# First layer norm taken apart: statistics in the tokenizer stage, scaling on ScalarE, VectorE and GpSimd inside the projection stage, edge tables summed between projection chunks

## The chip, the cores and the metric

The kernel runs on one core of one Trainium2 chip. The time is the device time of one launch in microseconds (us). Engines are named as in the profile: PE (TensorE), DVE (VectorE), ACT (ScalarE), POOL (GpSimd), SP (SyncE, used here for DMA issue). They run their own instruction streams and meet only through semaphores.

## What is computed

A convolution-like tokenizer makes 3136 tokens of width 64 from each of 4 images; 32 text tokens are appended, which gives 3168 tokens a batch entry. Then come two transformer-like layers:

```
h = tokenizer(x);  h = concat([h, txt], axis=1)          # [4, 3168, 64]
h = h + L0_attn(layernorm(h), edge_index, ...)           # <- the norm and the attention touched here
h = h + L0_ffn(layernorm(h), ...)                        # 16 experts, top 2
h = h + L1_attn(layernorm(h), ...)                       # masked attention over all tokens
h = h + L1_ffn(layernorm(h), ...)                        # 8 experts, top 2
def layernorm(x): return (x - mean(x)) / sqrt(var(x) + 1e-5)      # over the 64 channels
```

L0_attn has 8 heads of width 8 and a mask that is open on the diagonal and at 16384 random edges. All edges have both ends below 512, so only the first 512 tokens of a batch entry attend to others ("near" tokens); each of the rest attends to itself alone, so its output is one product with Wv Wo ("far" tokens). The kernel checks this at run time with a flag any_far and takes the near branch for this input.

## The kernel before, in words

Tokens lie 128 to a partition row: T = 100 tiles of 128x64, TPB = 25 tiles for each of B = 4 batch entries, in the SBUF tensor H. The program is a row of stages. Each engine ends a stage with `stage_end` (L175 holds its drain): it drains, adds one to a semaphore and waits until all five engines have done so.

**Stage 1** loads and sorts weights. **Stage 2** is the tokenizer: 28 chunks (7 for each image). PE makes a first product (L550), gate logits (L561), a last product (L571) and transposes of finished tokens (L582); ACT applies ReLU (L604) and the sigmoid (L615); DVE multiplies gates with image taps (L648, five a chunk), adds a bias (L626, `store`) and copies transposed tokens into H (L636, `into_tokens`, four chunks behind). POOL meanwhile issues 128 indirect DMAs (L518) that scatter ones into four edge tables in DRAM, and at the end waits for all of them.

**Stage 3** is the first norm. SP loads the four 1 MB edge tables into SBUF (L812). DVE takes statistics tile by tile with bn_stats (L757) and six small instructions for each batch entry (L759 to L765), ACT takes the square root (L797), DVE the reciprocal and the shift (L770, L771). ACT scales batches 0 to 2 with one Identity instruction a tile (L807), DVE scales batch 3 (L791). Between them DVE sums the edge tables with three additions of 128x2048 (L785) and thresholds them into the mask (L787). POOL and PE have nothing to do.

**Stage 4** starts with a load of any_far into a register and a branch. In the near branch the 100 normed tiles in Y are taken in 16 chunks, four a batch entry: (4, 8, 8, 5) tiles; the first of each four is the near one. For a chunk PE transposes (L1452) into banks 0 and 1, ACT copies the transposes to SBUF (L1602), and PE multiplies: for a near chunk first the q and k products (L1467), then v (L1476). ACT turns the q and k products into qf and, for k, qhi (L1583, L1590, `project`); DVE writes v into vx (L1688) or adds a far product to Y in place (L1693), and one chunk after each near chunk it runs `combine`: two casts (L1658) and four scalar_tensor_tensor (L1662), each of the latter reading two SBUF tensors. PE's products of chunk c wait for DVE's use of chunk c-2's (semaphore out_used >= c-1), and ACT's `project` of a batch waits for the `combine` of the batch before (comb_set), as both use the same four qf tiles. PE transposes chunk c+1 ahead of the products of c. POOL first sets the mask's diagonal (four affine_selects, L818), then writes constants into vx (L1416, L1418). After the 16 chunks come 64 units of scores: PE multiplies (L1497), adds the mask (L1500), DVE takes a maximum (L1701), ACT the exponential (L1614). The first scores wait for all chunks, all combines and the finished mask. POOL adds a bias to the far rows of Y (L1424) and later applies norms in fp32 tensor_tensor instructions of 128x1344 (L1437 to L1442).

The second feed-forward, attention and feed-forward stages follow; nothing in them is touched but the stage numbers.

Of the kernel before, what the change touches and what calls it, by code (L numbers as in the profile page):

```python
# [58 lines left out]
def build(nc, I, out):  # L59
# [42 lines left out]
    with ExitStack() as ctx:  # L102
# [45 lines left out]
        any_far = sb("any_far", [1, 1], I32)  # L148

        stage_done = sem("stage_done")  # L150
        stored = sem("stored")
        STAGES = 7
# [10 lines left out]
        ln_pool = sem("ln_pool")  # L163

# [145 lines left out]
        def late_loads(e):  # L310
# [7 lines left out]
            for b in range(B):  # L318
                load(H[IMG % P:IMG % P + TXT, b * TPB + TPB - 1, :], I["txt"][b])
# [153 lines left out]
        h1 = [sb(f"h1_{b}", [P, HALF], F32, ctx_t) for b in range(2)]  # L473
        NG = 3
# [123 lines left out]

        def tok_scalar(e):
# [7 lines left out]
            for c in range(NC):  # L607
                if c + 1 < NC:
                    relu(c + 1)
                for g in range(G5):  # L610
                    k = c * G5 + g
                    e.wait_ge(t_logit, k + 1)
                    if k >= NG:
                        e.wait_ge(t_gated, k + 1 - NG)
                    e.activation(gate[k % NG][:, :].rearrange("p (h w) -> p h w", w=HALF),  # L615
                                 tok_slot(SLOT["gate", k])[:, :, 0:HALF], ACT.Sigmoid, bias=bcol("tok_b2", g)).then_inc(t_gate, 1)

        def tok_vector(e):
# [19 lines left out]

            e.wait_ge(tok_zeroed, UB)
            for c in range(NC):  # L640
# [26 lines left out]
        stat = sb("stat", [P, 4, T])  # L667
        ctx_n = ExitStack()
        squares = [sb(f"squares{j}", [P, TPB, D], F32, ctx_n) for j in range(2)]
# [70 lines left out]

        ctx_n = ExitStack()
        cells = [sb(f"edge_cells{w}", [P, TPC, BANK], F32, ctx_n) for w in range(WAYS)]
        n_st = [sb(f"n0_stats{j}", [P, TPB, 6], F32, ctx_n) for j in range(2)]
        n_mom = [sb(f"n0_moments{j}", [P, 5, TPB], F32, ctx_n) for j in range(B)]
        ctx_n.close()
        n_var = sem("n0_var")
        n_std = sem("n0_std")
        n_set = sem("n0_set")
        n_dve = sem("n0_dve")

        def norm0_vector(e):
            ch = Chain(e, n_dve)

            def moments(b):
                st, m = n_st[b % 2], n_mom[b]
                for t in range(TPB):
                    a = e.bn_stats(st[:, t, :], H[:, b * TPB + t, :])  # L757
                ch.link(a)
                ch.mark(e.tensor_tensor(m[:, 0, :], st[:, :, 1], st[:, :, 4], ALU.add))  # L759
                ch.mark(e.tensor_tensor(m[:, 1, :], st[:, :, 1], st[:, :, 4], ALU.subtract))  # L760
                ch.link(e.tensor_tensor(m[:, 2, :], st[:, :, 2], st[:, :, 5], ALU.add))
                ch.link(e.scalar_tensor_tensor(out=m[:, 1, :], in0=m[:, 1, :], scalar=D / 4.0, in1=m[:, 1, :],
                                               op0=ALU.mult, op1=ALU.mult))
                ch.link(e.tensor_tensor(m[:, 2, :], m[:, 2, :], m[:, 1, :], ALU.add))
                e.tensor_scalar(m[:, 3, :], m[:, 2, :], 1.0 / D, LN_EPS, ALU.mult, ALU.add).then_inc(n_var, 1)  # L765

            def inverse(b):
                m = n_mom[b]
                e.wait_ge(n_std, b + 1)
                ch.link(e.reciprocal(m[:, 3, :], m[:, 3, :]))  # L770
                e.scalar_tensor_tensor(out=m[:, 4, :], in0=m[:, 0, :], scalar=-0.5, in1=m[:, 3, :],  # L771
                                       op0=ALU.mult, op1=ALU.mult).then_inc(n_set, 1)

            moments(0)
            for b in range(1, B):
                moments(b)
                inverse(b - 1)
            inverse(B - 1)
            total = cells[0][:, :, :]
            for w in range(1, WAYS):  # L780
                e.wait_ge(cells_loaded[w - 1], 16)
                e.wait_ge(cells_loaded[w], 16)
                if w >= 2:
                    e.wait_ge(cells_added, w - 1)
                e.tensor_tensor(total, total, cells[w][:, :, :], ALU.add).then_inc(cells_added, 1)  # L785
            e.wait_ge(cells_added, WAYS - 1)
            e.tensor_scalar(mask0[:, :, :], total, 0.5, MASKED, ALU.is_lt, ALU.mult).then_inc(mask_thresholded, 1)  # L787
            e.wait_ge(n_set, B)
            b = B - 1
            for t in range(TPB):  # L790
                e.tensor_scalar(Y[:, b * TPB + t, :], H[:, b * TPB + t, :], n_mom[b][:, 3, t:t + 1], n_mom[b][:, 4, t:t + 1],  # L791
                                ALU.mult, ALU.add)

        def norm0_scalar(e):
            def deviation(b):
                e.wait_ge(n_var, b + 1)
                e.activation(n_mom[b][:, 3, :], n_mom[b][:, 3, :], ACT.Sqrt).then_inc(n_std, 1)  # L797

            deviation(0)
            for b in range(B - 1):  # L800
# [1677 lines left out]
```

## Time and profile before

| what | us |
|---|---|
| median of three runs | 1781.99 (1778.42 to 1782.19) |
| the profiled execution's own time | 1780.95 |
| its span, first to last instruction | 1779.1 |
| tokenizer ends, norm stage starts | 249.9 |
| norm stage ends, projections start | 295.1 |
| first scores | 333.5 |

The profiled execution lies within 1.1 us of the median. The table's last three lines are read from the instructions in order of time. Over the whole span PE is busy 85%, DVE 67%, ACT 59% and POOL 41%, but the stages differ, so the shares say little of this change; what counts is the stretch from 240 to 340 us.

### The profile page before, as it was taken

The page shows a single profiled execution, that of the slowest core. Times are in us where ns is not written, and L with a number is a line of the kernel's source. Part 1 is how long each engine was busy: PE and PEld are TensorE (multiplying, and loading weights), DVE is VectorE, ACT ScalarE, POOL GpSimd, SP SyncE. Part 2 cuts the span into 40 slices and gives each one's busy share as a digit, 9 for nine tenths or more (in the row PEclk, how much of TensorE's full clock was granted, in tenths as well). Part 3 has the DMA queues.
Part 4 walks back from the last instruction along what each step waited for, and adds up shares of the span by engine and source line. Part 5 has one row for each costly group of instructions (what it writes and reads, how often), then busy time and mean ns, then how long its engine had stood idle before and what let it go on. Part 6 is the DMA issues. An engine that isn't in the chain of part 4 may idle for free. (4 is left out here: it accounts for less than half of the span.)

```text
span 1779.1 us, 24785 instructions
## 1 busy us (share of the span) xinstructions
PE 1513.1 (85%) x8256; PEld 666.6 (37%) x8256; DVE 1191.6 (67%) x2555; ACT 1046.9 (59%) x1827; POOL 737.8 (41%) x771
## 2 busy tenths in 40 slices
PE   0999943888862999999999597998989889599998
PEld 0666632555541333333333252333333233333333
DVE  4455565788856577877877555666666666588885
ACT  0444435676651577777777424545655555588875
POOL 2666741537223555565566201211221112255655
PEclk9999976999995999999999798989999999799999
DMA  9544020000001755555555000000000000265665
GB/s 233 99 77 78 2 95 1 0 1 1 1 1 33 174 132 121 128 137 120 129 136 140 4 1 1 1 1 1 1 1 1 0 1 1 59 139 115 132 138 117
DMA packets 92179, 113.64 MB, mean 64 GB/s; under 512 B 42808, under 2 KB 48656, under 8 KB 90768
## 3 DMA queue, kind: packets, MB, share of 16 engines
q1 hardware_dynamic: 84664, 107.14, 27.5%
q10 hardware_dynamic: 3288, 4.80, 0.9%
q8 instruction: 69, 1.13, 0.3%
q0 software_dynamic: 4096, 0.07, 0.2%
q14 instruction: 62, 0.51, 0.1%
HBM read 92.92 MB, written 8.78 MB: 57 GB/s over the span
## 5 line engine op out<-in xcount | busy, mean ns | idle before, releaser
L1293 POOL TENSOR_TENSOR f_total<-f_total,f_term 128x512 f32<-128x512 f32 (+1 forms) x286 | 360.2, 1259 | 290.9 <-DVE f_term L1265 275.7
L1118 ACT ACTIVATE f_hid<-bank,bias 128x1024 f32<-128x1024 f32 (+1 forms) x312 | 326.1, 1075 | 87.8 <-PE bank L967 85.8
L967 PE MATMUL bank<-f_XT,f_w 64*128 64x512 f32 (+1 forms) x1248 | 313.2, 613 | 14.0 <-ACT f_hid L1118 14.0
L2337 DVE TENSOR_REDUCE a_nm<-bank 128x1 f32<-128x1024 f32 (+5 forms) x204 | 206.1, 1023 | 141.6 <-PE bank L2163 76.3
L2250 ACT ACTIVATE a_prb<-bank,a_nm 128x1024 f32<-128x1024 f32 (+5 forms) x204 | 194.5, 955 | 172.0 <-DVE a_nm L2337 171.2
L979 PE MATMUL bank<-f_hid,f_w 128*64 128x512 f32 (+1 forms) x1248 | 292.5, 590 | 0.2 <-DVE f_term L1265 0.2
L1265 DVE SCALAR_TENSOR_TENSOR f_term<-bank,bias,f_wb 128x512 f32<-128x512 f32 (+1 forms) x286 | 205.7, 725 | 110.3 <-PE bank L979 95.9
L2163 PE MATMUL bank<-a_QT,a_KT 64*128 64x512 f32 (+4 forms) x848 | 213.1, 576 | 40.9 <-ACT a_prb L2250 38.8
L2101 POOL TENSOR_SCALAR a_vs<-Y,a_fc,a_tot 128x64 f32<-128x64 f32 x192 | 72.6, 393 | 325.7 <-DVE a_tot L2303 319.5
L2185 PE MATMUL bank<-a_prb,a_vs 128*64 128x512 f32 (+4 forms) x848 | 184.3, 541 | 0.9 <-POOL a_vs L2101 0.9
L967 PEld LDWEIGHTS bank<-f_XT,f_w 64*128 64x128 f32 x1248 | 104.4, 187 | 159.4 <-ACT f_hid L1118 78.4
L518 POOL DMA_INDIRECT edge_cells_dram<-edge_one,edge_cell x128 | 137.7, 1076 | 61.9 <-issue 34.5
L979 PEld LDWEIGHTS bank<-f_hid,f_w 128*64 128x64 f32 x1248 | 76.0, 136 | 197.2 <-issue 159.6
L2163 PEld LDWEIGHTS bank<-a_QT,a_KT 64*128 64x128 f32 x848 | 71.1, 192 | 162.9 <-ACT a_prb L2250 138.6
L648 DVE TENSOR_TENSOR gated<-gate,img_col 128x448 f32<-128x448 f32 x112 | 64.8, 620 | 69.8 <-ACT gate L615 69.8
L1614 ACT ACTIVATE a_prob<-bank,a_nmax 128x512 f32<-128x512 f32 x128 | 80.9, 686 | 36.5 <-DVE a_nmax L1701 35.4
L2185 PEld LDWEIGHTS bank<-a_prb,a_vs 128*64 128x64 f32 x848 | 56.5, 138 | 98.1 <-issue 72.4
L1701 DVE TENSOR_REDUCE a_nmax<-bank 128x2 f32<-128x1024 f32 x64 | 77.9, 1218 | 17.9 <-PE bank L1500 17.3
L1509 PE MATMUL bank<-ident,a_prob 128*128 128x128 f32 x512 | 75.4, 288 | 16.5 <-ACT a_prob L1614 14.4
L615 ACT ACTIVATE gate<-bank,bias 128x448 f32<-128x448 f32 x140 | 76.6, 638 | 5.9 <-PE bank L561 2.4
L1509 PEld LDWEIGHTS bank<-ident,a_prob 128*128 128x128 f32 x512 | 64.2, 149 | 34.5 <-ACT a_prob L1614 20.3
L604 ACT ACTIVATE h<-bank,bias 128x224 f32<-128x224 f32 x28 | 12.5, 447 | 102.5 <-PE bank L550 102.5
(288 smaller groups left out, 2121.5 us busy)
## 6 DMA issues: line engine op xcount, KB each, us to landing
f_wb<-f_gates_dram SPq DMA_DIRECT2D x156, 512.0 KB, 6.5
edge_cells_dram<-blank ACTq DMA_DIRECT2D x4, 1024.0 KB, 10.2
edge_cells<-edge_cells_dram SPq DMA_DIRECT2D x4, 1024.0 KB, 9.0
img_row<-img_col SPq DMA_DIRECT2D x4, 841.0 KB, 12.6
img_col<-img_col SPq DMA_DIRECT2D x4, 840.8 KB, 9.0
img_row<-img_col SPq DMA_DIRECT2D x4, 826.5 KB, 16.3
img_col<-in_x_dram SPq DMA_DIRECT2D x4, 784.0 KB, 8.2
out_dram<-H SPq DMA_DIRECT2D x9, 256.0 KB, 10.3
```

The lines of the kernel that those rows point to most:

```text
L518: e.indirect_dma_start(out=cells_dram[w][:, :], out_offset=bass.IndirectOffsetOnAxis(ap=edge_cell[:, j:j + 1], axis=0), in_=edge_one[:, :] ...
L967: mm = e.matmul(hidden_bank[n % 2][:, h, 0:w], w1[h * D:(h + 1) * D, x, :], XT[h * D:(h + 1) * D, s * BANK:s * BANK + w], start=True, stop ...
L979: mm = e.matmul(out_bank[n % YB][h * D:(h + 1) * D, 0:w], w2[:, x, :], hid[n % HR][:, h, 0:w], start=True, stop=True, skip_group_check=True)
L1118: e.activation(hid[n % HR][:, :, 0:w], hidden_bank[n % 2][:, :, 0:w], func, bias=bcol(name + "_b1", x)).then_inc(S["act_done"], 1)
L1265: e.scalar_tensor_tensor(out=dst[:, 0:w], in0=out_bank[n % YB][:, 0:w], scalar=bcol(name + "_b2", x), in1=wb[n // QUAD % WB_SLOTS][:, x % ...
L1293: e.tensor_tensor(total[s % 2][:, 0:w], total[s % 2][:, 0:w], term[k % TR][:, 0:w], ALU.add).then_inc(S["summed"], 1)
L1509: mm = e.transpose(bank[4 + i][:, k * P:(k + 1) * P], prob[(2 * u + i) % PR][:, k * P:(k + 1) * P], ident[:, :])
L1614: e.activation(prob[n % PR][:, :], bank[2 * (u % 2) + i][:, :], ACT.Exp, bias=nmax[:, n:n + 1]).then_inc(G["exp_ready"], 1)
L2163: mm = e.matmul(score_bank(u)[:, h, 0:ws[h]], KT[h * D:(h + 1) * D, t, :], QT[h * D:(h + 1) * D, c:c + ws[h]], start=True, stop=not diag, ...
L2185: mm = e.matmul(bank[4 + s][h * D:(h + 1) * D, 0:ws[h]], vs[u % VR][:, :], prb[u % R][:, h, 0:ws[h]], start=(j == 0), stop=(j == TPB - 1), ...
L2250: e.activation(p, src, ACT.Exp, bias=nm[t % RT][:, s:s + 1], accum_out=sm[t % RT][:, s:s + 1]).then_inc(Z["exp_ready"], 1)
L2337: e.tensor_reduce(nm[t % RT][:, s:s + 1], src, axes, ALU.max, negate=True).then_inc(Z["max_ready"], 1)
```

## The change

The norm's stage goes away (STAGES 7 to 6). Its work is spread out:

- **Statistics in the tokenizer.** After each `into_tokens`, DVE runs bn_stats on the tiles of the copy before (`stats`), and at the end of a batch entry the six small instructions. ACT takes one square root for batches 0 to 2 after its last sigmoid; DVE makes their factors near the end of the stage. The statistics of batch 3 end with the stage.
- **Scaling in the projection stage.** ACT takes the square root of batch 3, then scales the first 12 tiles of batch 0; DVE scales its other 13 tiles and makes the factors of batch 3; POOL, after its constants and after DVE's 13 tiles, scales batches 1 to 3 with two tensor_tensor instructions each, of 128x1600. PE waits before it transposes a chunk (`normed`).
- **Edge tables.** SP loads them at the start of the projection stage. DVE adds them (`edges`) ahead of chunks 11, 12 and 13 and thresholds ahead of chunk 14. The mask's diagonal on POOL moves behind the scaling.
- Buffers, semaphores and the other branch (far) follow; `stat` shares space now.

```
+        def n0_deviation(e, lo, hi):
+            e.wait_ge(n_var, hi)
+            v = n_fac[:, 0, lo * TPB:hi * TPB]
+            e.activation(v, v, ACT.Sqrt).then_inc(n_std, 1)
+        def n0_factors(e, ch, lo, hi, k):
+            inv, shift = n_fac[:, 0, lo * TPB:hi * TPB], n_fac[:, 1, lo * TPB:hi * TPB]
+            e.wait_ge(n_std, k)
+            ch.link(e.reciprocal(inv, inv))
+            e.scalar_tensor_tensor(out=shift, in0=shift, scalar=-0.5, in1=inv, op0=ALU.mult, op1=ALU.mult).then_inc(n_set, 1)
@@ tok_scalar, after the last sigmoid
+            n0_deviation(e, 0, B - 1)
@@ tok_vector
+            def stats(n):
+                b, r = divmod(n, TGROUPS)
+                e.wait_ge(t_inH, n + 1)
+                if n == TGROUPS - 1:
+                    e.wait_ge(txt_loaded, 16 * B)
+                for t in range(r * TPC, min((r + 1) * TPC, TPB)):
+                    last = e.bn_stats(n_st[:, t, :], H[:, b * TPB + t, :])
+                if r == TGROUPS - 1:
+                    ch.link(last)
...
                 if c >= TLAG:
                     into_tokens(c - TLAG)
+                if c > TLAG:
+                    stats(c - TLAG - 1)
...
             for n in range(NC - TLAG, NC):
                 into_tokens(n)
+                stats(n - 1)
+            n0_factors(e, ch, 0, B - 1, 1)
+            stats(NC - 1)
@@ near branch
         def near_gpsimd(e):
-            diagonal_gpsimd(e)
             for b in range(B):
                 e.memset(vx[b][:, :, :, :], 0.0).then_inc(G["vx_set"], 1)
                 e.wait_ge(G["vx_set"], 2 * b + 1)
                 e.memset(vx[b][:, :, :, DH:DH + 1], 1.0).then_inc(G["vx_set"], 1)
+            e.wait_ge(G["y_dve"], DVE_TILES)
+            for b in range(1, B):
+                e.wait_ge(n_set, 1 if b < B - 1 else 2)
+                e.tensor_tensor(rows_of(Y, b), rows_of(H, b), fac_over_d(0, b), ALU.mult).then_inc(G["y_pool"], 1)
+                e.wait_ge(G["y_pool"], 2 * b - 1)
+                e.tensor_tensor(rows_of(Y, b), rows_of(Y, b), fac_over_d(1, b), ALU.add).then_inc(G["y_pool"], 1)
+            diagonal_gpsimd(e)
@@ near_scalar, ahead of the chunks (ACT_TILES = 12)
+            n0_deviation(e, B - 1, B)
+            e.wait_ge(n_set, 1)
+            for t in range(ACT_TILES):
+                e.activation(Y[:, t, :], H[:, t, :], ACT.Identity, bias=n_fac[:, 1, t:t + 1], scale=n_fac[:, 0, t:t + 1]
+                             ).then_inc(G["y_act"], 1)
@@ near_vector
+            e.wait_ge(n_set, 1)
+            for t in range(ACT_TILES, TPB):
+                e.tensor_scalar(Y[:, t, :], H[:, t, :], n_fac[:, 0, t:t + 1], n_fac[:, 1, t:t + 1], ALU.mult, ALU.add
+                                ).then_inc(G["y_dve"], 1)
+            n0_factors(e, Chain(e, n_dve, tok_links), B - 1, B, 2)
             for c in range(NCHUNK):
                 b, t, n = CHUNKS[c]
+                if 1 <= c - EDGES_AT <= WAYS:      # EDGES_AT = 10, WAYS = 4
+                    edges(c - EDGES_AT)
                 e.wait_ge(G["out_ready"], c + 1)
@@ every engine
-            stage_end(e, 3)
```

## Rows read from the trace of the kernel before

**Rows 1.** Busy time by stretch: window, length, engines, PEclk, DMA share, GB/s.
```profile
200.00:240.00 40.00, 38.89 (x353) 26.62 (x351) 24.34 (x48) 18.62 (x35) 31.03 (x30) 1.00 0.02 2
250.00:295.00 45.00, 0.00 (x0) 0.00 (x0) 31.85 (x161) 26.91 (x80) 0.00 (x0) 0.50 0.26 94
263.00:265.00 2.00, 0.00 (x0) 0.00 (x0) 1.93 (x15) 2.00 (x8) 0.00 (x0) 0.50 0.01 4
337.00:340.00 3.00, 2.87 (x11) 1.96 (x12) 1.07 (x1) 1.45 (x4) 3.00 (x2) 0.50 0.00 0
```
**Rows 2.** Instructions in order of time, end of the tokenizer: start, us, engine, line.
```profile
242.46 1.27 DVE L636 COPY H<-bank 128x256 f32<-128x256 f32 x4
246.07 0.97 POOL L518 DMA_INDIRECT edge_cells_dram<-edge_one,edge_cell  x1 [0.31 <-issue]
249.88 3.27 DVE L757 BATCH_NORM_STATS2 n_stats<-H 128x6 f32<-128x64 f32 x25 [6.15 <-POOLq L175]
254.07 0.18 DVE L765 TENSOR_SCALAR n_moments<-n_moments 128x25 f32<-128x25 f32 x1
```
**Rows 3.** The same view, the norm stage.
```profile
259.01 8.39 ACT L807 ACTIVATE Y<-H,n_moments 128x64 f32<-128x64 f32 x25 [0.22 <-DVE n_moments L771]
280.36 7.14 DVE L785 TENSOR_TENSOR edge_cells<-edge_cells 128x2048 f32<-128x2048 f32 x3
287.54 1.23 DVE L787 TENSOR_SCALAR mask<-edge_cells 128x2048 bf16<-128x2048 f32 x1
288.68 5.65 DVE L791 TENSOR_SCALAR Y<-H,n_moments 128x64 f32<-128x64 f32 x25
295.07 2.65 POOL L818 TENSOR_SCALAR_AFFINE_SELECT mask<-mask 128x512 bf16<-128x512 bf16 x4 [48.03 <-SPq L175]
295.10 1.54 PE L1452 MATMUL bank<-ident,Y 128*128 128x128 f32 x6 [51.76 <-SPq L175]
```
**Rows 4.** The same view, one tokenizer chunk in the steady part.
```profile
180.58 1.70 DVE L648 TENSOR_TENSOR gated<-gate,img_col 128x448 f32<-128x448 f32 x3 [2.29 <-ACT gate L615]
180.79 1.26 POOL L518 DMA_INDIRECT edge_cells_dram<-edge_one,edge_cell  x1 [0.30 <-issue]
184.39 0.91 DVE L626 TENSOR_SCALAR tokT<-bank,bias 64x224 f32<-64x224 f32 x2 [0.59 <-PE bank L571]
```
**Rows 5.** The same view, the first projection chunks.
```profile
296.56 3.17 PE L1467 MATMUL bank<-a_XT,a_qk_rep 64*128 64x256 f32 x16
297.67 0.95 POOL L1416 MEMSET a_vx<- 128x1024 f32 x1
302.34 0.42 DVE L1658 CAST a_qhi<-a_qf 128x512 fp32r<-128x512 f32 x1
302.80 0.75 DVE L1662 SCALAR_TENSOR_TENSOR a_q<-a_qhi,a_lo_neg,a_qf 128x512 fp32r<-128x512 f32 x1
304.77 0.38 PE L1452 MATMUL bank<-ident,Y 128*128 128x128 f32 x2
308.40 0.71 PE L1476 MATMUL bank<-a_wv_bd,a_XT 128*128 128x128 f32 x4
```
**Rows 6.** The view of one line, a POOL operation: ns min/median/max.
```profile
L1437 POOL TENSOR_TENSOR Y<-Y,far_norm_moments x4: 2434/2438/2444, 390.2 to 430.6; 128x1344 f32<-128x1344 f32 x4
```
**Rows 7.** In order of time, DVE and POOL during the scores.
```profile
409.55 3.05 POOL L1442 TENSOR_TENSOR H<-H,Y 128x1344 f32<-128x1344 f32 x1
410.73 1.97 DVE L1388 TENSOR_TENSOR far_norm_moments<-far_norm_stats 128x42 f32<-128x42 f32 x1
412.61 0.23 DVE L1389 TENSOR_TENSOR far_norm_moments<-far_norm_stats 128x42 f32<-128x42 f32 x1
```
**Rows 8.** In order of time, the end of the projections.
```profile
323.40 1.07 DVE L1693 TENSOR_TENSOR Y<-Y,bank 128x512 f32<-128x512 f32 x2
332.14 1.08 DVE L1693 TENSOR_TENSOR Y<-Y,bank 128x512 f32<-128x512 f32 x2
333.48 0.50 PE L1497 MATMUL bank<-a_k,a_q 32*128 32x512 f32 x2 [1.51 <-DVE Y L1693]
```

More of the change, by code:

```diff
@@ L163, in build @@
         ln_pool = sem("ln_pool")
+        txt_loaded = sem("txt_loaded")
+        n_var = sem("n0_var")
+        n_std = sem("n0_std")
+        n_set = sem("n0_set")
+        n_dve = sem("n0_dve")
         def W(name, i=0, n=P):
@@ L751, in norm0_vector @@
[L751 to L800, printed above, removed]
-                if b < B - 2:
-                    deviation(b + 1)
-                e.wait_ge(n_set, b + 1)
-                for t in range(TPB):
-                    if b == B - 2 and t == TPB // 2:
-                        deviation(B - 1)
-                    e.activation(Y[:, b * TPB + t, :], H[:, b * TPB + t, :], ACT.Identity, bias=n_mom[b][:, 4, t:t + 1],
-                                 scale=n_mom[b][:, 3, t:t + 1])
@@ L1346, in build @@
         qhi = [sb(f"a0_qhi{j}", [P, BANK], F32R, ctx_p) for j in range(2 * SETS)]
+        cells = [sb(f"edge_cells{w}", [P, TPC, BANK], F32, ctx_p) for w in range(WAYS - 1)] + [cell_last]
         ctx_p.close()
@@ L1354, in build @@
                    "s_ready max_ready exp_ready p_turned p_copied_a p_copied_v attended o_copied o_turned r_ready att_ready "
[L1355 to L1356 removed]
+                   "att_turned att_copied w_ready w_added far_biased "
+                   "y_act y_dve y_pool")
+        mid_sems = [sem(f"mid_{j}") for j in range(32)]
         far_stage = sem("far_stage")
@@ L1411, in add_beta, with fac_over_d, normed, near_sync @@
             e.wait_ge(ln_beta, B)
+        ACT_TILES = 12
+        DVE_TILES = TPB - ACT_TILES
+        EDGES_AT = 10
+        def fac_over_d(row, b):
+            return n_fac[:, row, b * TPB:(b + 1) * TPB].unsqueeze(2).broadcast_to([P, TPB, D])
+        def normed(e, c):
+            b, t, n = CHUNKS[c]
+            if b > 0:
+                e.wait_ge(G["y_pool"], 2 * b)
+            elif t + n <= ACT_TILES:
+                e.wait_ge(G["y_act"], t + n)
+            else:
+                e.wait_ge(G["y_dve"], t + n - ACT_TILES)
+        def near_sync(e):
+            for w in range(WAYS):
+                e.dma_start(cells[w][:, :, :], cells_dram[w][:, :].rearrange("(t p k) o -> p t (k o)", p=P, k=BANK)
+                            ).then_inc(cells_loaded[w], 16)
         def near_gpsimd(e):
-            diagonal_gpsimd(e)
             for b in range(B):
@@ L1981, in far_vector, with norm0_far_scalar, norm0_far_vector, near_only @@
             e.wait_ge(FS["zeroed"], TPB + (1 + START))
-        def near_or_far(e, near, far_, norm1=None, norm2=None):
+        def norm0_far_scalar(e):
+            n0_deviation(e, B - 1, B)
+            e.wait_ge(n_set, 2)
+            for t in range(T):
+                e.activation(Y[:, t, :], H[:, t, :], ACT.Identity, bias=n_fac[:, 1, t:t + 1], scale=n_fac[:, 0, t:t + 1])
+        def norm0_far_vector(e):
+            n0_factors(e, Chain(e, n_dve, 6 * B + 1), B - 1, B, 2)
+        def near_only(e, near):
+            beyond = e.value_load(any_far[0:1, 0:1])
+            with e.If(beyond <= 0):
+                near(e)
+        def near_or_far(e, near, far_, norm0=None, norm1=None, norm2=None):
             beyond = e.value_load(any_far[0:1, 0:1])
@@ L2361, in _ @@
             stage_end(e, 2)
-            norm0_sync(e)
-            for stage in range(3, 5):
-                stage_end(e, stage)
+            near_only(e, near_sync)
+            stage_end(e, 3)
             f0["c_sync"](e, None)
-            for stage in range(5, 7):
+            for stage in range(4, 6):
                 stage_end(e, stage)
```

90 lines of the change are left out of this document (49 added, 41 removed).

## The prediction, made before the changed kernel was run

> **What bounds the kernel now.** I read the view of cores first (one core, span 1779.1 us, mean clock 0.943), then the busy time by stretch. From 200 to 240 us PE is busy 38.89 of 40 us: PE sets the tokenizer's pace. From 250 to 295 us PE and POOL do nothing while DVE works 31.85 and ACT 26.91 us of 45 [rows 1]: the norm is a stage of its own, and all of it is on the path. Next I read the instructions in order of time around both ends of that stretch. DVE is through with the tokenizer at 242.46 + 1.27 = 243.73, but its next instruction starts at 249.88, released by POOL's queue: the last scatter ends at 247.04 and POOL then waits for its DMAs. So POOL ends the tokenizer, 6.15 us behind DVE [rows 2]. The norm stage runs from 249.88 to 295.07, 45.2 us, first along ACT's scaling, then along the edge sums (7.14), the threshold (1.23) and DVE's scaling (5.65) [rows 3]. The first scores are at 333.48, released by DVE's last addition to Y [rows 8]. I follow the change from one landmark to the next: stage start, first q/k products (296.56), a later batch's products, first scores. Behind the scores nothing changes.
>
> **Statistics in the tokenizer: nothing.** A tile's bn_stats costs 3.27/25 = 0.131 us [rows 2], four tiles 0.52 us a chunk; the six small instructions take 254.25 - 253.15 = 1.1 us, once an image. They stand before DVE's `store`, ahead of which DVE is idle 0.59 us, and before the next multiplications, ahead of which it is idle 2.29 us [rows 4]: 0.52, or 0.13 + 1.1 = 1.3 at an image's end, fits into 2.88. `store`'s reader on PE is the next chunk's last product, behind a whole phase of gates, so a store late by 0.8 us delays nothing. Without this cover it would be 13 + 4 x 1.1 = 17.5 us. At the end there is a tail: 243.73 + 4 x 0.52 for tiles, some 0.8 for the factors of 75 columns (an estimate from 25-column instructions), 0.2 + 1.1 for the last tile and batch 3's moments: 247.9. POOL releases the stage at 249.88, so 2 us are to spare. ACT's square root and its table load follow the last sigmoid, when ACT is idle anyway. POOL's scatters take 1.26 us instead of 0.97 beside DVE's multiplications, which read two SBUF tensors [rows 2, 4]. If bn_stats did the same, 0.3 us on every second scatter or so during 13 us of statistics would be some 2 us, since POOL ends the stage; below nothing it can't go, as no scatter is removed. I take 0.
>
> **The stage start.** The barrier of the norm stage goes, but the branch now follows the tokenizer's barrier. Drain, barrier and branch took from 288.68 + 5.65 = 294.33 to 295.07, 0.74 us [rows 3], so the branch alone is between 0 and 0.7; I take 0.5: work starts at 250.4. I count t from there.
>
> **The front of the projections: +40.7.** ACT: square root 0.2 and 12 tiles of 8.39/25 = 0.336 [rows 3] end at t = 4.25. Its first copy (L1602) stands behind them in its queue, and PE, which could turn chunk 0 at t = 1.6, waits for ACT for chunk 1's transposes, issued ahead of the first products. These took 1.54 us for six at the low clock [rows 3], so about 1.05 for four, and the products start at t = 5.45, at 255.85. Before they started at 296.56 [rows 5]: 40.7 us earlier. The clock was at its low level (0.50) all through the idle stretch [rows 1]; PE still idles from 243 to 252, so I give no gain for it. DVE's 13 tiles take 13 x 0.226 = 2.9 [rows 3] and their first reader is chunk 2, behind chunks 0 and 1. The edge tables' DMAs, which had landed by 263 [rows 1], are needed at t over 30.
>
> **POOL's scaling, and the port.** Eight memsets take some 4 x 1.1 = 4.3 us (0.95 for the large one [rows 5]). Then six instructions of 1600 columns: the like one of 1344 took 2.44 [rows 6], so 2.9 each, up to 3.6 by the 3.05 of an instruction with two full operands [rows 7]. Batch 1 is in Y at t = 10.1 (11.5); PE turns it at 304.77 [rows 5], which is t = 304.77 - 291.1 = 13.7. Later batches come every 5.9 us and are wanted every 8.7 (323.40 to 332.14 [rows 8]). So POOL's results are in time. But what is beside them on DVE is not. At 410.73 a DVE tensor_tensor of 42 columns with two SBUF operands took 1.97 us, ending at 412.70, just behind POOL's tensor_tensor (409.55 + 3.05 = 412.60); the next of the same form took 0.23 [rows 7]. DVE stood until POOL had finished. `combine` has four instructions that read two SBUF tensors (0.75 each [rows 5]); before, POOL idled beside all of them. Batch 0's combine comes at t = 302.34 - 291.1 = 11.2, in the third POOL instruction (10.2 to 13.1). If each takes its turn behind one POOL instruction: first at 13.1 to 13.85, POOL to 16.75, second to 17.5, POOL to 20.4, third to 21.1, POOL's last to 24.0, fourth to 24.7. Before it would be done at t = 14.9. Behind it in DVE's queue is chunk 2's addition (25.3), and PE's v product of chunk 4 waits for that: 25.4 instead of 308.40 - 291.1 = 17.3 [rows 5]. ACT's `project` of batch 1 waits for each combined tile too and ends at 26.5. Of these 8.1 us some 1.5 come back, because ACT then copies chunk 6 (26.8) right behind instead of at the old distance. I take 6.6 us lost; POOL is through at 24, so batches 1 to 3 pay nothing. Ends: nothing lost (no lock, or POOL's turns shorter), and some 10 lost if the casts (0.42) also take turns and the memsets hold DVE's 13 tiles up, starting POOL 3 us later.
>
> The Trainium skill (SBUF — State Buffer, Who interferes with whom) says that a DVE instruction with two SBUF inputs contends with a GpSimd instruction that reads SBUF, that copies and casts in the two-port modes do too, and that whoever starts first blocks the other for its whole length. By this rule the casts queue as well and the loss is 7.3 instead of 6.6. The row of 1.97 us agrees for the two-input case; no row here shows a cast beside POOL.
>
> **The edge tables: -6.6.** They stand in DVE's queue where it is nearly the bound. In old times: chunk 10's addition issues until 324.0 (323.40 [rows 8] and half of the pair). Addition 1 (7.14/3 = 2.38) to 326.4, chunk 11 to 326.75, addition 2 to 329.1, chunk 12 to 329.5, addition 3 to 331.9, chunk 13 to 332.5, batch 3's combine (two of 0.42 and four of 0.75 [rows 5], 3.6 with their overlaps) to 336.1, threshold (1.15) to 337.3. Only then the diagonal on POOL, 2.65 [rows 3]: mask finished at 340.0, first scores at 340.1 instead of 333.48 [rows 8]. Chunks 14 and 15 end at 338.2, before that. So of 8.3 + 2.65 us of work 6.6 show. What goes with the last chunks can't be less than the diagonal and the threshold (3.8) less DVE's 1.1 us of last additions: between 3 and 9. PE idles some 6 us ahead of the scores and begins them at the low clock, but it was low from 337 to 340 before as well [rows 1]; I take 0, up to 2 either way. POOL's bias (L1424) starts with the scores as before.
>
> **Sum.** 40.7 - 6.6 - 6.6 = 27.5 us off the profiled execution's 1780.95 (span 1779.1), which is 1.0 below the median 1781.99. From the median: 1754.5; I forecast 1754. Own range with the bounds above: 1749 to 1761.
>
> **Rivals.**
> 1. *The port costs nothing*: 40.7 - 6.6 = 34.1, 1748. For it: POOL's and DVE's instructions overlap elsewhere (bn_stats, PSUM copies) at full speed. Against: the 1.97 us row [rows 7], but it is one of four of its line. With edge sums cheaper too, 1745. Chance 0.20.
> 2. *Waits add up*: casts take turns, memsets hold DVE (10 lost), scatters stretch (2), branch 0.7 and clock 2: 40.7 - 10 - 6.6 - 2 - 2 = 20, 1762. Chance 0.20.
> 3. *Slower than before*: POOL's instructions of 128x1600 with a broadcast operand are much longer than 2.9. Combine 0 ends at about 6.5 + 6d for d us each; the 27.5 us are gone when d has risen by 27.5/6 = 4.6, so from d = 7.5 on; at d = 9 it is 1791. For it: batch 1 to 3's Y hangs on one engine. Against: 2.44 us for 1344 columns, four times alike [rows 6]. Chance 0.03.
> 4. *It doesn't do what it says*: a wait puts the norm back in series (n_set for batch 3, or y_pool), so that the projections of batches 1 to 3 run at POOL's pace plus waits and half is lost: about 1768. Against: POOL's 5.9 us a batch is below 8.7. Chance 0.04.
>
> The forecast has 0.53. Range for 8 in 10: from rival 1 to rival 2, 1746 to 1764. A measurement of this kernel tells some 0.2% (3.6 us) from no change: faster 0.95, within 0.02, slower 0.03.
>
> **What would show it.** In the changed profile: first q/k products at about 256 (front); DVE's combine of batch 0 with instructions of 2 to 3.5 us instead of 0.75, each ending with a POOL instruction, and only that batch's (port); in the tokenizer DVE's idle time before the multiplications shrunk from 2.29 but there, and the stage still released by POOL at 249.9 (statistics); three additions of 2.4 us between chunks 10 and 13 and the first scores 8 us behind the last product (edges), at about 306. It is wrong if the combine's instructions stay at 0.75, if POOL's take over 4 us, or if DVE's tail releases the tokenizer.

## The result, and the profile after

The changed kernel takes 1752.14 us (median of four runs, 1748.35 to 1754.78) against 1780.2 (four runs, 1778.0 to 1782.19): ratio 0.9849, interval 0.9825 to 0.9873. The medians differ by 28.1 us, the ratio stands for 26.9 (22.6 to 31.2). The forecast was 1754, range 1746 to 1764. A second set of four runs, timed later, gave 1751.7 against 1777.37, 25.7 us less, ratio 0.9851 (0.9833 to 0.9869).

The profiled execution took 1748.35 (span 1746.6, clock 0.951), 32.6 us less than the profiled one before. These are its landmarks beside those of before, in us from the span's start:

| landmark | before | after | earlier by |
|---|---|---|---|
| first norm's or projections' start | 249.9 / 295.1 | 249.67 | 45.4 |
| first q/k products | 296.56 | 254.96 | 41.60 |
| q/k products of batch 2 | 315.22 | 282.18 | 33.04 |
| first scores | 333.48 | 306.51 | 26.97 |
| end (the run's time) | 1780.95 | 1748.35 | 32.6 |

The change ends with the first scores. From there to the end the same code took 1447.5 us before and 1441.8 after; over the eleven profiles of the experiments below the same stretch is 1441.7 to 1449.4. So of the 32.6 us some 27 are the change's, which is about what the two sets of runs say (25.7 and 28.1 by their medians), and the rest is this one execution's.

The busy time by stretch shows where the new critical part lies. Columns as in [rows 1].

```profile
259.00:265.00 6.00, 4.74 (x36) 4.29 (x36) 4.15 (x4) 4.53 (x10) 5.92 (x3) 0.94 0.59 222
270.00:275.00 5.00, 0.20 (x1) 0.20 (x2) 5.00 (x5) 2.14 (x4) 2.27 (x1) 0.50 0.00 0
275.00:278.00 3.00, 3.00 (x15) 3.00 (x16) 0.57 (x2) 1.50 (x3) 0.00 (x0) 0.50 0.00 0
278.00:281.00 3.00, 3.00 (x19) 2.96 (x19) 2.31 (x5) 0.65 (x3) 0.00 (x0) 0.63 0.00 0
281.00:290.00 9.00, 7.26 (x59) 6.05 (x57) 7.03 (x13) 5.58 (x12) 0.00 (x0) 1.00 0.01 3
290.00:300.00 10.00, 7.28 (x56) 6.04 (x55) 9.96 (x10) 6.24 (x12) 0.00 (x0) 1.00 0.00 0
```

From 270 to 275 PE works 0.20 of 5 us and DVE all 5, with five instructions: one hole in the projections. From 275 PE is busy again, with its granted clock at 0.50, the lower of its two levels (1.2 GHz), until about 280. From 290 to 300 DVE is busy 9.96 of 10. Instructions in order of time say why.

```profile
229.84 1.70 DVE L690 TENSOR_TENSOR gated<-gate,img_col 128x448 f32<-128x448 f32 x3 [1.65 <-ACT gate L636]
245.26 0.97 POOL L526 DMA_INDIRECT edge_cells_dram<-edge_one,edge_cell  x1 [0.30 <-issue]
248.16 0.18 DVE L679 TENSOR_SCALAR n_factors<-n_moments 128x25 f32<-128x25 f32 x1
249.67 0.22 ACT L611 ACTIVATE n_factors<-n_factors 128x25 f32<-128x25 f32 x1 [11.13 <-POOLq L181]
249.75 4.50 DVE L1711 TENSOR_SCALAR Y<-H,n_factors 128x64 f32<-128x64 f32 x13 [1.42 <-POOLq L181]
249.80 4.07 ACT L1602 ACTIVATE Y<-H,n_factors 128x64 f32<-128x64 f32 x12
...
254.34 2.87 POOL L1421 TENSOR_TENSOR Y<-H,n_factors 128x1600 f32<-128x1600 f32 x1 [0.21 <-DVE Y L1711]
254.51 2.74 DVE L618 SCALAR_TENSOR_TENSOR n_factors<-n_factors 128x25 f32<-128x25 f32 x1
254.96 3.79 PE L1474 MATMUL bank<-a_XT,a_qk_rep 64*128 64x256 f32 x16
260.11 2.87 POOL L1421 TENSOR_TENSOR Y<-H,n_factors 128x1600 f32<-128x1600 f32 x1
261.85 1.42 DVE L1670 CAST a_qhi<-a_qf 128x512 fp32r<-128x512 f32 x1
263.06 2.93 POOL L1423 TENSOR_TENSOR Y<-Y,n_factors 128x1600 f32<-128x1600 f32 x1
263.30 3.24 DVE L1674 SCALAR_TENSOR_TENSOR a_q<-a_qhi,a_lo_neg,a_qf 128x512 fp32r<-128x512 f32 x1
265.96 3.31 POOL L1421 TENSOR_TENSOR Y<-H,n_factors 128x1600 f32<-128x1600 f32 x1
266.46 3.09 DVE L1670 CAST a_qhi<-a_qf 128x512 fp32r<-128x512 f32 x1
269.35 2.93 POOL L1423 TENSOR_TENSOR Y<-Y,n_factors 128x1600 f32<-128x1600 f32 x1
269.59 3.24 DVE L1674 SCALAR_TENSOR_TENSOR a_q<-a_qhi,a_lo_neg,a_qf 128x512 fp32r<-128x512 f32 x1
272.75 1.40 DVE L1674 SCALAR_TENSOR_TENSOR a_k<-a_qhi,a_lo_neg,a_qf 128x512 fp32r<-128x512 f32 x2
274.80 1.22 PE L1483 MATMUL bank<-a_wv_bd,a_XT 128*128 128x128 f32 x4 [7.31 <-DVE Y L1726]
...
302.47 1.22 DVE L1707 TENSOR_SCALAR mask<-edge_cells 128x2048 bf16<-128x2048 f32 x1
303.76 2.65 POOL L791 TENSOR_SCALAR_AFFINE_SELECT mask<-mask 128x512 bf16<-128x512 bf16 x4 [31.49 <-DVE mask L1707]
306.51 0.79 PE L1504 MATMUL bank<-a_k,a_q 32*128 32x512 f32 x2 [6.34 <-POOL mask L791]
```

Read DVE against POOL. The cast of 261.85, 0.42 us before [rows 5], ends 0.3 us behind POOL's instruction of 260.11. The scalar_tensor_tensor of 263.30, 0.75 before, ends 0.55 behind POOL's of 263.06. And POOL's of 265.96 takes 3.31 instead of 2.87, as it waits for DVE in turn. Four of combine 0's six instructions are held; the last two (272.75, 1.40 for both) are free, since POOL ended at 272.28. Even the factors' instruction of 25 columns took 2.74 (254.51), though nobody waited for that. So engines of this kernel meet not only through semaphores: below, "the port" is the name for what makes DVE and POOL take turns at SBUF; the runs show the turns, not how they are made. PE's v product waits 7.31 us for chunk 2's addition, which stands behind all this in DVE's queue. In the tail the first scores are released by the mask's diagonal, 6.34 us after PE's last projection.

### The profile page after: what moved, and what is told of

Read it like the earlier page. It is cut to its first block and busy times, and to the rows that moved or that the text cites. A ratio compares the mean times of both kernels' runs of the same rounds, so it can differ in the third digit from the quotient of the medians.

```text
span 1746.6 us, 24722 instructions
## 1 busy us (share of the span) xinstructions
PE 1513.5 (87%) x8256; PEld 667.8 (38%) x8256; DVE 1198.3 (69%) x2539; ACT 1025.7 (59%) x1762; POOL 756.5 (43%) x777
## 3 DMA queue, kind: packets, MB, share of 16 engines
q8 instruction: 69, 1.13, 0.3%
```

## Experiments

The landmarks of all profiled runs, and the distances that take out the start, which wanders (below). "Start" is the first instruction of the projection stage; the first q/k products are those of batch 0, the third those of batch 2.

| kernel | start | start to 1st q/k | 1st to 3rd q/k | 3rd q/k to scores | time of this run |
|---|---|---|---|---|---|
| before | | | 18.66 | 18.26 | 1780.95 |
| changed | 249.67 | 5.29 | 27.22 | 24.33 | 1748.35 |
| a_again | 251.31 | 5.30 | 26.68 | 24.33 | 1752.29 |
| e1_polite | 253.60 | 5.30 | 18.58 | 25.79 | 1746.45 |
| e2_no_sums | 250.16 | 5.29 | 26.40 | 20.98 | 1747.07 |
| e3_threshold_first | 251.20 | 5.30 | 26.69 | 23.78 | 1752.17 |
| e4_stats_twice | 252.33 | 5.29 | 26.13 | 24.59 | 1757.74 |
| e5_writes_only | 250.64 | 5.30 | 19.27 | 24.34 | 1743.08 |
| e6_zero_on_dve | 251.49 | 5.30 | 26.66 | 24.33 | 1755.98 |
| e7_half_scatter | 248.96 | 5.30 | 27.43 | 24.33 | 1748.09 |
| v1_three | 249.04 | 5.30 | 19.28 | 24.61 | 1743.24 |
| v2_two | 252.37 | 5.30 | 19.20 | 24.38 | 1742.97 |
| e8_pool_beside | | | 32.29 | 18.26 | 1797.00 |

**The port: take the overlap away.** One wait more on POOL:

```
                 e.wait_ge(n_set, 1 if b < B - 1 else 2)
+                if b > 1:
+                    e.wait_ge(G["comb_set"], 2 * SETS * (b - 1))
```

> The changed kernel with one more wait on POOL: its scaling of batch 2 starts only when DVE's combine of batch 0 is done, that of batch 3 only when the combine of batch 1 is done. Theory (port): DVE's casts and scalar_tensor_tensor of combine 0 were long (1.4 to 3.2 us) because POOL's scaling ran beside them. Then all are back at 0.42 and 0.75 us, the q/k products of batch 2 start about 18.7 us behind the first ones (as in the kernel before) instead of 27.2, first scores at about 298 instead of 306.5, and the time falls by about 8.5, to 1743.5. Rival (something else at the start slows DVE, as the edge tables' DMAs until 263 us or the low clock of PE): combine stays long and nothing is won, 1752. Rival (POOL then comes too late with batch 3): PE waits for Y in batch 3, and under 4 us are won, 1748 or more.

Timed in four runs: 1747.0 (1742.29 to 1747.66), ratio to before 0.981 (0.9789 to 0.9831). From the first to the third q/k products it is 18.58 us, the distance of before. DVE and POOL of e1_polite, instructions in order of time:

```profile
264.60 0.42 DVE L1672 CAST a_qhi<-a_qf 128x512 fp32r<-128x512 f32 x1
265.05 0.75 DVE L1676 SCALAR_TENSOR_TENSOR a_q<-a_qhi,a_lo_neg,a_qf 128x512 fp32r<-128x512 f32 x1
268.40 2.87 POOL L1423 TENSOR_TENSOR Y<-H,n_factors 128x1600 f32<-128x1600 f32 x1 [4.31 <-DVE a_k L1676]
273.34 1.16 DVE L1672 CAST a_qhi<-a_qf 128x512 fp32r<-128x512 f32 x1
282.09 1.89 DVE L1672 CAST a_qhi<-a_qf 128x512 fp32r<-128x512 f32 x1
```

The 18.58 flatters a little: 0.7 us of the difference lie ahead of the hole. From the first to the second q/k products it is 9.83 us here and 10.53 in the changed kernel, as PE's granted clock rose 2.2 us behind the start of the first products and not 4.8 (read in slices of half a microsecond), and these took 3.09 us for 3.79. Two kernels below without the hole, but with first products of 3.79 us, e5_writes_only and v1_three, have 19.3 from first to third. So the hole is worth 7.9 us.

Combine 0 is back at 0.42 and 0.75, and POOL starts when it is through; the edge tables' DMAs and PE's low clock at the start were there as before, so they were not the cause. Of the 8.6 us, 1.5 are lost again: POOL's 5.8 us don't quite fit between two combines, the first cast of combine 1 and of combine 2 wait (1.16 and 1.89), and from combine 2 on DVE has no idle time left (24.33 becomes 25.79). Start to scores is 49.67 instead of 56.84: 7.2 less, where 8.5 were expected. The median fell by 5, where 8.5 were expected too; this profile began 3.9 us later than the changed kernel's.

**The port by itself, in the kernel before.** Nothing of the change, but six instructions on POOL that nobody needs, and a wait for them ahead of the first scores (POOL is through with them at 322.9, so the wait itself costs nothing):

```
+            for k in range(6):
+                e.tensor_tensor(aside[:, :, :], rows_of(H, k % B), rows_of(H, k % B)[:, :, 0:1].broadcast_to([P, TPB, D]),
+                                ALU.mult).then_inc(aside_set, 1)
+                e.wait_ge(aside_set, k + 1)
```

> The kernel before, unchanged but for six extra tensor_tensor instructions of 128x1600 on POOL (reading H, writing a spare tile that nobody reads), behind its constants for vx, so from about 302 us, and a wait for them ahead of the first scores. It prices the port by itself, with none of the change's other parts. Theory (each two-input or cast instruction of DVE takes its turn behind one POOL instruction): all six of combine 0 are held, 1.4 to 3.3 us each; combine 0 ends at 306.0 + about 17 = 323; third q/k products at about 331 instead of 315.2; first scores at about 349 instead of 333.5; time about 16 more than before, 1795. Rival (DVE's instructions overlap with POOL's, and the changed kernel's long combine came from something of its own): combine stays at 0.42 and 0.75, first scores at 333.5, time as before, 1779.

1797.0 in one run, against a median of 1778.12 for the kernel before, timed beside it. DVE of e8_pool_beside, and PE's first scores, in order of time:

```profile
304.73 2.63 DVE L1664 CAST a_qhi<-a_qf 128x512 fp32r<-128x512 f32 x1
307.40 3.22 DVE L1668 SCALAR_TENSOR_TENSOR a_q<-a_qhi,a_lo_neg,a_qf 128x512 fp32r<-128x512 f32 x1
310.55 3.07 DVE L1664 CAST a_qhi<-a_qf 128x512 fp32r<-128x512 f32 x1
313.66 3.22 DVE L1668 SCALAR_TENSOR_TENSOR a_q<-a_qhi,a_lo_neg,a_qf 128x512 fp32r<-128x512 f32 x1
316.80 6.59 DVE L1668 SCALAR_TENSOR_TENSOR a_k<-a_qhi,a_lo_neg,a_qf 128x512 fp32r<-128x512 f32 x2
323.32 1.07 DVE L1699 TENSOR_TENSOR Y<-Y,bank 128x512 f32<-128x512 f32 x2
349.38 0.50 PE L1502 MATMUL bank<-a_k,a_q 32*128 32x512 f32 x2 [1.51 <-DVE Y L1699]
```

Six POOL instructions, six DVE instructions, strictly in turns, the last two too although DVE issues them back to back (6.59 for both). Combine 0 ends at 323.4 as expected. From first to third q/k products 32.29 instead of 18.66, so 13.6 us for a POOL that does nothing useful; this profile's projections started 2.3 us later than before's, hence the first scores at 349.4. With the changed kernel and e1_polite this settles the port as the cause of the hole.

**Does POOL have to read?** Its scaling of batches 2 and 3 replaced by memsets of the same 128x1600 (these batches are not normed); the multiplication is shown, the addition behind it is replaced in the same way:

```
-                    e.tensor_tensor(rows_of(Y, b), rows_of(H, b), fac_over_d(0, b), ALU.mult).then_inc(G["y_pool"], 1)
+                    e.memset(rows_of(Y, b), 0.5).then_inc(G["y_pool"], 1)
```

> The changed kernel with POOL writing constants (memset, 128x1600, two a batch) into batches 2 and 3 of Y in place of scaling, so these batches are not normed. POOL's instructions then only write SBUF, at some 1.5 us each (0.95 for 1024 columns). Theory (the two-input case needs POOL's read side): DVE's scalar_tensor_tensor of combine 0 stay at 0.75, the casts may be held by up to 1.5. Rival (any POOL instruction blocks DVE, reads or not): the scalar_tensor_tensor are held too, up to 1.5 us each. The memsets end at about 266, so at most the first cast and the first two scalar_tensor_tensor meet them. First scores at 298 to 300.

DVE and POOL of e5_writes_only, instructions in order of time:

```profile
262.55 1.43 POOL L1428 MEMSET Y<- 128x1600 f32 x1
263.12 1.13 DVE L1675 CAST a_qhi<-a_qf 128x512 fp32r<-128x512 f32 x1
263.92 1.70 POOL L1426 MEMSET Y<- 128x1600 f32 x1
264.29 0.75 DVE L1679 SCALAR_TENSOR_TENSOR a_q<-a_qhi,a_lo_neg,a_qf 128x512 fp32r<-128x512 f32 x1
264.96 0.95 DVE L1675 CAST a_qhi<-a_qf 128x512 fp32r<-128x512 f32 x1
265.68 1.59 POOL L1428 MEMSET Y<- 128x1600 f32 x1
```

The scalar_tensor_tensor runs at 0.75 inside a memset; the casts wait (1.13 and 0.95 instead of 0.42) and hold the memset behind them (1.70 instead of 1.43). So the two-input instructions are held only by a POOL instruction that reads, the casts by one that only writes as well; neither the kernel before nor the changed one shows this difference. The Trainium skill (SBUF — State Buffer, Who interferes with whom) states it: a DVE instruction with two SBUF inputs contends with a GpSimd instruction that reads SBUF and not with one that only writes it, and a cast in a two-port mode contends with GpSimd. These rows (0.75 inside a memset, 1.13 and 0.95 for a cast) agree. First scores at 299.55, in the expected band.

**What the edge sums cost where they stand.** The three additions left out (the mask then knows only the first table, so the kernel leaves out part of the edges):

```
-                    e.tensor_tensor(total, total, cells[k][:, :, :], ALU.add).then_inc(cells_added, 1)
+                    e.sem_inc(cells_added, 1)
```

> The changed kernel without the three additions of edge tables; the threshold works on the first table alone, so part of the edges is left out of the mask. It prices the additions where they stand. Theory (DVE's queue ends the projections): of 3 x 2.3 = 6.9 us, what does not fit into DVE's idle time of the last chunks shows, some 4 to 5 us: first scores at about 302 instead of 306.5, and the time lower by as much, 1747.5. Rival (the additions are hidden between the chunks, as they were meant to be, and the threshold and diagonal alone show): first scores within 1 us of 306.5, 1752.

Third q/k products to scores: 20.98 instead of 24.33, so the sums cost 3.35 of their 6.9 us; DVE's idle time took the rest. Against the kernel before's 18.26, threshold and diagonal cost the other 2.7. The time, 1747.07, is one run.

**Threshold ahead of the last combine:**

```
-                if 1 <= c - EDGES_AT <= WAYS:
+                if 1 <= c - EDGES_AT < WAYS:
                     edges(c - EDGES_AT)
+                if c - EDGES_AT == WAYS - 1:
+                    edges(WAYS)
```

> The changed kernel with the threshold right behind the third addition (before chunk 13 is added), so ahead of the combine of batch 3, and the diagonal on POOL beside that combine. Theory (port): the diagonal's four instructions of 0.66 us read SBUF and hold up to four of DVE's combine instructions by up to 0.66 each; DVE ends at 304.7 + 1 to 2.6; first scores at 305.5 to 307, so 0 to 1 us won of the 2.65 of the diagonal. Rival (short POOL instructions cost DVE nothing): first scores at 304.8, 1.7 us won.

The last stretch ahead of the scores in e3_threshold_first, instructions in order of time:

```profile
300.72 3.13 POOL L791 TENSOR_SCALAR_AFFINE_SELECT mask<-mask 128x512 bf16<-128x512 bf16 x4 [26.90 <-DVE mask L1707]
301.64 0.98 DVE L1674 SCALAR_TENSOR_TENSOR a_q<-a_qhi,a_lo_neg,a_qf 128x512 fp32r<-128x512 f32 x1
302.55 0.83 DVE L1670 CAST a_qhi<-a_qf 128x512 fp32r<-128x512 f32 x1
306.97 0.79 PE L1504 MATMUL bank<-a_k,a_q 32*128 32x512 f32 x2 [3.77 <-DVE Y L1728]
```

0.55 us won (23.78 for 24.33). Part of the diagonal's cover is paid back through the port: 0.98 for 0.75, 0.83 for 0.42, and POOL's four instructions take 3.13 for 2.65. DVE's last addition, not the mask, now releases the scores.

**The tokenizer: what ends it, and what the statistics cost.** Four runs. In a_again nothing is edited:

> The changed kernel itself once more, beside the others of this call. It tells how far its landmarks wander from run to run. Theory (the tokenizer's end is POOL's, and POOL's waits for its scatter DMAs differ from run to run): the projections start anywhere from 249.7 to 253.6, first products 5.3 us and first scores 56.8 us behind that start, each within 0.2; median 1748 to 1755. Rival (the start is fixed and the engines' durations wander): the start is at 249.7 and the distances behind it differ.

Start at 251.31, distances as expected (5.30; 56.31 to the scores, where the changed kernel's profile had 56.84). Over the runs in the table POOL's last scatter ends anywhere from 245.6 to 250.2, and unless DVE is later the start follows it 3.44 us behind. In e7_half_scatter (`for j in range(E_PER // 2)`, which leaves out half of the edges) POOL is done at 152.3, long before:

> The changed kernel with 64 of the 128 scatters, so half of the edges are left out. POOL is then done long before the tokenizer ends. Theory (POOL ends the stage in the changed kernel, with DVE's tail of statistics 1.4 us ahead of it): the projections start 0.7 us behind DVE's last statistics instruction, at 248.8 to 249.5, which is 1 to 4 us earlier than with all scatters; time 1749 to 1752. Rival (something else ends the stage, as PE's or ACT's drain): the start stays at 249.7 or later with DVE done for over 1 us. Both starts are also where the price of the statistics in the tail can be read: before, DVE ended at 243.7.

The statistics' last instruction and the first of the projections in e7_half_scatter, in order of time:

```profile
248.09 0.18 DVE L679 TENSOR_SCALAR n_factors<-n_moments 128x25 f32<-128x25 f32 x1
248.96 0.22 ACT L611 ACTIVATE n_factors<-n_factors 128x25 f32<-128x25 f32 x1 [10.48 <-DVEq L181]
```

Now DVE's queue is the releaser, and the start is 0.7 us behind its last statistics instruction. So that is the floor, 249.0 in this run. DVE's last statistics instruction wanders too, between 247.6 and 249.1 where the tokenizer is the changed kernel's; behind it and its 0.7 us POOL adds 0.6 in the changed kernel's profile and up to 5.2 in others (e1_polite). In e4_stats_twice each bn_stats runs twice:

```
+                    e.bn_stats(n_st2[:, t, :], H[:, b * TPB + t, :])
                     last = e.bn_stats(n_st[:, t, :], H[:, b * TPB + t, :])
```

> The changed kernel with each bn_stats run twice (the first into a spare tile), 13 us more of DVE work in the tokenizer. Theory (the statistics are hidden): PE's tokenizer chunks keep their distance; only the tail of DVE grows, by some 2.5 us to 250.7, so that DVE may end the stage then, at most 1 us later than POOL would. Rival (statistics delay the gates or slow POOL's scatters): the last L579 product moves later by several us, or POOL's last scatter does, beyond the 4 us by which it wanders anyway.

DVE's last statistics instruction starts at 251.45, the start follows at 252.33. PE's last L579 product starts at 240.99, against 239.84 and 240.19 in the changed kernel and 239.20 to 240.80 in the others; so 13 us more of DVE work moved PE's chunks by about 1 us at most, 0.7 of it between the last two (3.90 us apart instead of 3.22). DVE's tail behind PE's last product grew by 2.1 us (10.46 for 8.32). In e6_zero_on_dve the memsets ahead of POOL's scatters moved to DVE (same two lines, in tok_vector):

> The changed kernel with the two memsets of tokT (5.5 us at the tokenizer's start, ahead of POOL's scatters) moved to DVE, which is idle there. Theory (POOL's scatters end the tokenizer): POOL ends 4 to 5.5 us earlier, DVE's tail of statistics takes its place at 248.2, and the projections start at 248.4 to 249, which is 1.3 us earlier than in the changed kernel's profile and up to 5 earlier than in the worst one. Rival (DVE's memsets delay the first gates and so every chunk): DVE's tail and the start move later by some 1 to 3 us.

That was wrong for this run: POOL's last scatter ends at 248.05, between the changed kernel's 246.23 and a_again's 247.87 on one side and e1_polite's 250.16 on the other, and the start is 251.49. The fifth scatter of e6_zero_on_dve:

```profile
55.82 0.97 POOL L523 DMA_INDIRECT edge_cells_dram<-edge_one,edge_cell  x1 [7.84 <-DMA edge_cells_dram<-edge_one,edge_cell]
```

The first scatter is 4.5 us earlier, at 42.93, but the fifth waits for the first's DMA. With the changed kernel's own tokenizer the fifth starts at 56.8 to 57.0 in four profiles and at 51.6 to 52.0 in three others (a_again: 51.83), so nothing is gained there. Over the stage POOL's waits for scatter DMAs are 34.1 us, against 26.4 in the changed kernel, 27.8 in a_again and 29.9 in e1_polite. v1_three (below) has the same move, with 29.4 us of waits, the earliest end of the scatters (245.60) and nearly the earliest start (249.04). Two runs of an end that wanders by 3.9 us anyway don't tell whether the move is worth anything. The rival, that DVE's memsets delay the gates, isn't borne out: DVE's first multiplication is at 53.19, in a_again at 53.03.

**Versions.** v1_three holds e1's wait, the move of the memsets, and a mask thresholded slice by slice:

```
+                    for t in range(TPC):
+                        e.tensor_scalar(mask0[:, t, :], cells[0][:, t, :], 0.5, MASKED, ALU.is_lt, ALU.mult).then_inc(mask_cut, 1)
...
+                if u < TPC:
+                    e.wait_ge(mask_thresholded, u + 1)
```

> Three edits together on the changed kernel: POOL's scaling of batches 2 and 3 waits for the combine before (as in e1_polite), tokT is cleared by DVE (as in e6_zero_on_dve), and the mask is thresholded and given its diagonal slice by slice, with the first four scores waiting each for its own slice. Theory: 7.2 us by the first, 1.3 to 4 by the second, 1.5 by the third: first scores at about 248.6 + 49.6 - 1.5 = 296.7, time 1741. Rival (the gains overlap: DVE's queue ends the projections whatever POOL does): first scores at 299 or later, time 1745.

1743.51 (1742.70 to 1745.16), ratio to before 0.9809 (0.9791 to 0.9826). Threshold and first scores of v1_three, in order of time:

```profile
295.60 1.43 DVE L1711 TENSOR_SCALAR mask<-edge_cells 128x512 bf16<-128x512 f32 x4
298.23 0.79 PE L1508 MATMUL bank<-a_k,a_q 32*128 32x512 f32 x2 [4.16 <-POOL mask L791]
```

Start to scores is 49.19 us, 0.5 less than in e1_polite, where 1.5 were expected. The slices did give their part: from the start of the threshold to the first scores it is 2.63 us, in e1_polite 4.04 (299.23 to 303.27), so 1.4 less. But 0.7 more went by ahead of the second q/k products, where PE's first products took 3.79 us as in the changed kernel, and combine 2's first cast waited 0.2 longer (2.12 for 1.89). What the scores now wait for last is argued: the profile names the mask, but the one slice that they need was set at 297.5, and DVE's last additions end at 298.0.

> The changed kernel with the first and third edit of v1_three (POOL's scaling waits for the combine before, the mask in slices), and tokT cleared by POOL as before, since its move to DVE won nothing by itself. Theory: start of the projections to first scores 49.2 us as in v1_three, start anywhere in 249.7 to 253.6, time 1743.5, within 1.5 of v1_three. Rival (the move was worth something in v1_three, whose start was the earliest of all, 249.0): 1745 or more.

1744.54 (five runs, 1742.97 to 1747.26), ratio 0.9815 (0.9794 to 0.9835); start to scores 48.88. From the third q/k products to the scores it is 24.38, against 25.79 in e1_polite with the same wait of combine 2's first cast (1.89): again 1.4 for the slices. v1_three and v2_two can't be told apart by time, nor either from e1_polite (0.981), which has one edit; v2_two has the shortest distance from start to scores and leaves out the move, and is the one I would keep. Against the changed kernel (ratios 0.9849 and 0.9851 in two sets) all three are some 0.35 to 0.4% faster; the intervals only just meet (theirs end at 0.9826 to 0.9835, the changed kernel's begin at 0.9825 and 0.9833).

## Why the prediction came out right, and the step that missed

**Statistics: nothing.** Right. In an ordinary chunk DVE's idle time ahead of the multiplications stays 2.29, at an image's end it is 1.65. POOL's scatters were not stretched either: 138.3 us for the 128 of them, before 137.6. The tail ended at 248.34 (forecast 247.9). What I had not weighed is that the stage can't start before 0.7 us behind DVE's tail, which left 0.6 us to spare and not 2, and that this depends on POOL's wandering end; without POOL's end, e7_half_scatter shows DVE's tail as the floor.

**Start and front.** Start 249.67 for 250.4. From POOL's last scatter to the start it is 3.44 us, 0.6 more than in [rows 2], so the branch costs what I took; the scatter ended 0.8 earlier. First q/k products 5.29 behind the start for 5.45: 41.6 us won for 40.7.

**POOL's scaling, and the port.** 2.87 us an instruction for 2.9. Combine 0 ended at t = 24.5 (24.7), chunk 4's v product came at t = 25.1 (25.4). The row of 1.97 us [rows 7] was enough to see it. I had counted four held instructions; it was two casts and two scalar_tensor_tensor, the last two being free.

**The step that missed** is the term behind it, the 1.5 us that I let come back. Delay at the v product: 274.80 - 266.80 = 8.0 (266.80 is 254.96 + 308.40 - 296.56). Of these, 7.4 are the hold by the port (9.31 us from the second q/k products to the v product, before 1.92), less than my 8.1. The other 0.6 stood there already at the second q/k products (10.53 us behind the first, before 9.92): PE's clock rose 4.8 us behind the start of the first products, before 2.4. Delay at the third q/k products: 8.56, so 0.56 more and not 1.5 less. I had ACT copy chunk 6 at once but PE at full speed. PE had idled 7.31 us, and its granted clock was 0.50 until 278 and 0.63 on average until 281; its five groups from v product to the last L1483 ahead of chunk 8 took 1.22 + 1.06 + 1.91 + 0.85 + 1.63 = 6.67 us, in the kernel before 0.71 + 0.60 + 1.06 + 0.49 + 1.16 = 4.02. Two of these groups, in the changed kernel, then in the kernel before, and the second of them in a_again:

```profile
276.67 1.91 PE L1483 MATMUL bank<-a_wvo_bd,a_XT 128*128 128x128 f32 x8
279.01 1.63 PE L1483 MATMUL bank<-a_wvo_bd,a_XT 128*128 128x128 f32 x8
...
309.39 1.06 PE L1476 MATMUL bank<-a_wvo_bd,a_XT 128*128 128x128 f32 x8
312.52 1.16 PE L1476 MATMUL bank<-a_wvo_bd,a_XT 128*128 128x128 f32 x8 [1.74 <-ACT a_XT L1602]
...
280.65 1.10 PE L1483 MATMUL bank<-a_wvo_bd,a_XT 128*128 128x128 f32 x8
```

Before, PE waited 1.74 us for ACT's copies there; in the changed kernel that wait is gone, so time did come back, and PE's slower work took it and more. The low clock stood in the forecast only for the stretch ahead of the first products; here its price is 2.65. The same code run again bears this out: in a_again the clock rose 4.3 us behind the v product instead of 5.4, the last group took 1.10 for 1.63, and from the v product to the third q/k products it was 6.85 us instead of 7.38, where the kernel before has 6.82. In e1_polite, where PE has no such hole, the clock is 1.00 from 265 on. No run changed the clock alone.

**Edge tables.** 24.33 - 18.26 = 6.07 for 6.6. e2_no_sums splits it: 3.35 for the sums, 2.7 for threshold and diagonal. From PE's last product to the first scores it was 6.34 us, not the 8 that I named as a sign.

**Sum.** 41.60 - 8.56 - 6.07 = 26.97 where 27.5 was forecast: 0.9 too little in front, 2.0 too little for the port, 0.5 too much for the edges. That they all but cancel is luck, and so is how near this one profile comes: with a_again's first scores, at 307.62, the same sum gives 25.9, and the runs themselves spread by 6.

Of the rivals, the free port falls with e1_polite and e8_pool_beside, and slow POOL instructions fall with 2.87 us. Waits that add up to 1762 were right in part: the casts took turns, DVE's 13 tiles took 4.50 us for 2.9, and the clock cost PE time in two places; but the tiles hardly delayed POOL's scaling (it began at t = 4.7, forecast 4.3), the scatters were hardly stretched, and the 8.56 stayed below the 10. A norm back in series falls with PE waiting nowhere for Y behind the second chunk.

## What to carry to other kernels

When idle POOL takes over elementwise work, look at what DVE does beside it: here each cast or two-input instruction of DVE that met a long SBUF-reading POOL instruction cost the rest of that instruction, and one row of an unusually long tiny DVE instruction was enough to foresee it. A single wait that starts POOL's work behind DVE's sensitive block shortened the way to the first scores by 7 us in one profile, and the median by 5.

A stretch in which PE waits can cost more than the wait: here its next products took 2.65 us longer at the low clock, and the idle time that PE had there before covered all but 0.6. Work that is moved between chunks is hidden only as far as that engine's idle time reaches, and where it ends last the whole chain behind it (threshold, diagonal) shows too.

## What the runs showed of the hardware that I had not expected

- DVE and POOL take strict turns, one instruction each, also when DVE issues two back to back (6.59 us for two of 0.75 in e8_pool_beside), and POOL is held by DVE in return (3.31 for 2.87).
- DVE's 13 scaling instructions of 64 columns took 4.50/13 = 0.35 us each beside POOL's memsets and ACT's scaling, against 0.226 alone [rows 3]. One instruction took 0.305 us alone and 0.90 here by the median, near the 0.95 of a large memset, and some three got through for each memset. Casts beside memsets waited as well, so the port may be the cause; no run took the memsets away.
- POOL's scatter end wanders by 3.9 us (246.2 to 250.2) between executions of the same tokenizer code. Scatters started 4.5 us earlier waited longer for their DMAs in one run (34.1 us in all, against 26.4 to 29.9) and as long as ever in another (29.4).
- PE's granted clock rose 2.2 us (e1_polite) to 5.3 us (e5_writes_only) behind the start of the same first products, which took 3.09 us in the one and 3.79 in the other.
